# Two biases folded into row 127 of the weights, and the rounding remainder of the hidden layer taken from PSUM

## The chip, the cores and the metric

The kernel runs on 1 core of one Trainium2 chip. The metric is the device time of one execution in microseconds (us). The engines are named as the profile names them: PE is TensorE, ACT is ScalarE, DVE is VectorE, POOL is GpSimd, SP is SyncE (here it only issues DMAs).

## What is computed

One pre-LayerNorm layer on `x` of 8 sequences x 512 tokens x 128 features. First a chunked delta-rule attention with decays (chunk recurrence, triangular solve per chunk). Then a mixture of 8 experts, to which the change belongs:

```python
x = x + ffn(layernorm(x))          # no gain, no bias in the layernorm
probs = softmax(x @ Wr + br)       # router, 8 experts
gate  = probs * keep               # top-p mask, 0.8
h = relu(einsum('bth,ehf->betf', x, W1) + b1[None, :, None, :])
y = einsum('betf,efh->beth', h, W2) + b2[None, :, None, :]
out = einsum('bte,beth->bth', gate, y)
```

A row that comes out of this layernorm sums to zero over its 128 features. So its product with `W1` is the same if one row of `W1` is subtracted from all rows; the subtracted row becomes zero and its place is free.

## The kernel before

Tokens are worked in 8 **slots**, one for each pair (n, h): block n of 128 tokens (4 blocks), half h of the 8 sequences, so 4 tiles of 128 tokens. A head (norms, first attention block, preparation of the weights) comes before the first slot. A slot runs 32 **units** u = 4e + c: expert e, quarter c of its 512 hidden features. Around the units of one slot's expert layer the attention of the two following groups is woven in ("back" and "front"), at fixed unit numbers (tables `FRONT`, `BACK`, `PREP_AT`, `ROUTER_AT`). Every engine has its own hand-written order of instructions, and semaphores join them; an engine that waits holds up all that stands behind in its own order.

What one unit does, and the lines that the prediction speaks of:

- PE `up(u)` (L1433): 3 matmuls, `xp` (the normed rows, transposed) times `w1p`, into PSUM bank 4 or 5 by turns. Both factors are split in a high and a low float16 part, hence 3 products. `up(u)` waits until the bank is free: before, until ACT's high part of unit u - 2 is made (semaphore `hhi`).
- ACT L614: the hidden row relu(PSUM + b1) in float32 into `hf` (which lies in the first 2 experts of `w1f`, so the profile calls it w1f). ACT L618: the same again as float16, `hp` high part. In the units with c = 0, L618 first waits (`dn_ps`) until PE is through with the `down` of expert e - 2, which read the same half of `hp`.
- DVE L1077: the low part, `hf` minus the high part.
- PE `down` (L1420): 12 matmuls of unit u - 5's expert. It stands in PE's order directly behind `up(u)`. The last `down` of expert e - 2 stands behind `up` of unit 4e.
- DVE L1058 (gather): adds a finished `down` to the output rows, gated.

The **preparation** of the next slot's rows is spread over units 19 to 30: DVE statistics (L953, L960), three Newton steps for 1/sqrt, DVE normed rows `xn` (L978, called rk), PE transposes (L1392, unit 24), ACT high part of `xp` (L596), DVE low part (L983, unit 26), PE router matmuls (L1398, unit 27), DVE logits (L989 to L995, behind the low part of unit 28).

In the **head**, ACT squares all weights in pieces (L557, `wsq`) to scale them, then `high_1(e)` writes the float16 high part of `W1`, DVE `split_low(e)` its low part; DVE works two Newton steps at a time (`norms`, L732 to L734) between the attention's products. POOL makes constants, then solves the first triangular blocks (`solve(0, 1)`, 62 small operations), then copies the keys (L401, L393).

```python
act.activation(hf[u % 2], bank[UP[u % 2]][:, :], ACT.Relu, bias=b1s[:, e, c:c + 1],
               scale=H_SCALE).then_inc(m["hf"], 1)
if c == 0:
    act.wait_ge(m["dn_ps"], done(n, h, E, e))
act.activation(hp[e % 2][:, 0, c, :], bank[UP[u % 2]][:, :], ACT.Relu,
               bias=b1s[:, e, c:c + 1], scale=H_SCALE).then_inc(m["hhi"], 1)
```

Of the kernel before, what the change touches and what calls it, by code (L numbers as in the profile page):

```python
# [23 lines left out]
P = 128  # L24
# [9 lines left out]
X_SCALE = 16.0  # L34
H_SCALE = 2.0 ** -6
# [14 lines left out]
def preln_layer(nc, x_in, W_write, W_read, W_alpha, W_beta, A_log, dt_bias, Wr, br, W1, b1, W2, b2, out):  # L50
# [13 lines left out]
    with ctx:  # L64
# [3 lines left out]
        def sem(name):  # L68
# [83 lines left out]
        mr_ = {k: sb("m_" + k, [P, TILES]) for k in ("ve", "r", "q", "mx", "sum", "rs")}  # L152
# [15 lines left out]
        def gq(bk):  # L168
# [24 lines left out]
        b1T_ps, b1T_sb = sem("b1T_ps"), sem("b1T_sb")  # L193
# [261 lines left out]
        def _(act):  # L455
# [3 lines left out]
            assert len(small) == NSMALL - 6  # L459
# [92 lines left out]
            def weight_squares(k, i):  # L552
# [4 lines left out]
                act.activation(squares[k][:, part], w[:, part], ACT.Square,  # L557
                               accum_out=wsq[:, PIECES * k + i:PIECES * k + i + 1]).then_inc(w_squares, 1)
# [104 lines left out]
            pieces(2, 3)  # L663
            for h in range(H):
# [37 lines left out]
        def _(dve):  # L702
# [94 lines left out]
            def weight_bounds():  # L797
# [3 lines left out]
                dve.wait_ge(b1T_sb, 1)  # L801
                for k, t in ((2, wrf[:, :]), (3, b1s[:, :, :].rearrange("p e c -> p (e c)"))):
# [759 lines left out]
```

## Time and profile before

| what | value |
|---|---|
| median of 3 runs | 566.28 us (564.53 to 566.79) |
| the profiled execution, its time | 566.99 us |
| its span, first to last instruction | 565.3 us |
| mean granted clock of PE, 1 is 2.4 GHz | 0.971 |
| busy: PE, ACT, DVE, POOL | 513.6, 424.2, 419.6, 205.9 us |

Busy time is an average over the head and 8 slots. The chain that ended last tells which engine's work sets the end; a table by stretches tells how much of a slot PE stands idle; the timeline of a few units tells which wait ended last. The trace gives start and duration of each instruction; a row with x3 is three of them merged.

### The profile page before, as it was taken

How to read it: one execution, taken by the hardware profiler on the slowest of the kernel's cores; microseconds unless marked ns; L12 is line 12 of the kernel's file. 1: busy time of each engine (PE TensorE's matmuls, PEld its weight loads, DVE VectorE, ACT ScalarE, POOL GpSimd, SP SyncE). 2: the span in 40 equal slices, each digit the busy share in tenths (PEclk: the TensorE clock that was granted, in tenths of full speed). 3: DMA queues.
4: the chain of work that ended last, by engine and by line, in shares of the span. 5: the costliest groups of instructions: out<-in, count | busy, mean ns of one | idle time of the engine just before them, and what ended most of it. 6: DMA issues, size and time to landing. Idle time of an engine off the chain costs nothing.

```text
span 565.3 us, 13673 instructions
## 1 busy us (share of the span) xinstructions
PE 513.6 (91%) x5115; PEld 400.5 (71%) x5115; DVE 419.6 (74%) x1191; ACT 424.2 (75%) x787; POOL 205.9 (36%) x496
## 2 busy tenths in 40 slices
PE   6967978997999899998999799989999899989996
PEld 5857965785688567875788578866787578756775
DVE  5766577788786968777776878686877786778675
ACT  1575549877786689677976798668967797679894
POOL 6028320287048800882068503880088100000000
PEclk8798797999999999999999999999999999999999
DMA  7810000100020001000020002000100000000000
GB/s 220 240 47 1 11 0 1 43 2 1 10 63 1 2 12 43 20 3 10 6 57 1 10 3 63 1 3 10 43 20 2 11 1 20 2 1 2 20 1 20
DMA packets 25201, 14.53 MB, mean 26 GB/s; under 512 B 9608, under 2 KB 23216, under 8 KB 25136
## 3 DMA queue, kind: packets, MB, share of 16 engines
q1 hardware_dynamic: 24784, 13.52, 9.2%
q8 instruction: 40, 0.66, 0.5%
q14 instruction: 25, 0.20, 0.1%
q10 hardware_dynamic: 352, 0.15, 0.1%
HBM read 10.65 MB, written 3.02 MB: 24 GB/s over the span
## 4 chain that ended last, share of the span: by engine, by line
PE 72%; DVE 15%; ACT 7%; issue 4%; DMA 1%; DVEq 0%; ACTq 0%
PE bank L1433 23%; PE bank L1420 22%; DVE hp L1077 6%; PE bank L1300 3%; ACT hp L618 3%; ACT w1f L614 2%; PE bank L1320 2%; PE bank L1338 2%; PE bank L1410 2%; PE bank L1241 1%; PE bank L1214 1%; PE bank L1341 1%; PE bank L1259 1%; PE bank L1322 1%; PE bank L1330 1%
## 5 line engine op out<-in xcount | busy, mean ns | idle before, releaser
L1077 DVE TENSOR_TENSOR hp<-w1f,hp 128x512 f16<-128x512 f32 x256 | 179.0, 699 | 90.1 <-ACT hp L618 89.4
L1420 PEld LDWEIGHTS bank<-w2p,hp 128*128 128x128 f16 x3072 | 192.4, 98 | 71.3 <-issue 10.7
L614 ACT ACTIVATE w1f<-bank,b1s 128x512 f32<-128x512 f32 x256 | 177.6, 694 | 66.1 <-PE bank L1433 59.9
L1420 PE MATMUL bank<-w2p,hp 128*128 128x128 f16 x3072 | 213.5, 219 | 8.1 <-DVE x_all L1058 8.1
L1433 PE MATMUL bank<-xp,w1p 128*128 128x512 f16 x768 | 209.6, 382 | 5.2 <-ACT hp L618 5.1
L618 ACT ACTIVATE hp<-bank,b1s 128x512 f16<-128x512 f32 x256 | 177.0, 691 | 0.0
L1433 PEld LDWEIGHTS bank<-xp,w1p 128*128 128x128 f16 x768 | 67.8, 98 | 43.4 <-ACT hp L618 6.5
L437 POOL TENSOR_TENSOR Yb<-Yb,Yt 128x120 f32<-128x120 f32 (+14 forms) x210 | 85.0, 405 | 16.5
L1058 DVE SCALAR_TENSOR_TENSOR x_all<-bank,gates,x_all 128x128 f32<-128x128 f32 x256 | 87.5, 344 | 3.5 <-PE bank L1420 1.8
L435 POOL TENSOR_TENSOR Yt<-Zb,Yb 128x120 f32<-128x120 f32 (+14 forms) x210 | 83.1, 396 | 16.5
L409 POOL TENSOR_TENSOR x_all<-Qs,x_all 128x512 f32<-128x512 f32 x6 | 7.7, 1282 | 158.2 <-ACT Qs L516 158.2
L1300 PE MATMUL bank<-X,LT 128*128 128x128 f32 x160 | 23.2, 289 | 2.3 <-DVE X L871 1.6
L864 DVE TENSOR_TENSOR Tn<-bank,join 128x512 f32<-128x512 f32 x20 | 13.8, 688 | 12.0 <-PE bank L1300 11.9
L1300 PEld LDWEIGHTS bank<-X,LT 128*128 128x128 f32 x160 | 20.1, 198 | 3.3 <-DVE X L871 2.4
L435 POOL TENSOR_TENSOR Yt<-Zb,unit 128x128 f32<-128x128 f32 x7 | 3.0, 422 | 45.6 <-DMA Zb<-lt_blocks 45.6
L596 ACT ACTIVATE xp<-bank 128x512 f16<-128x512 f32 x8 | 4.8, 597 | 19.1 <-PE bank L1392 19.1
L1392 PE MATMUL bank<-ident,rk 128*128 128x128 f32 x32 | 5.2, 285 | 13.7 <-DVE rk L978 13.7
L546 ACT ACTIVATE XT<-bank 128x512 f32<-128x512 f32 x12 | 7.1, 596 | 12.6 <-PE bank L1306 12.6
L486 ACT ACTIVATE x_all<-x_all,sc_nmr,sc_one 128x128 f32<-128x128 f32 x32 | 16.3, 517 | 0.0
L1214 PE MATMUL bank<-ident 128*128 128x128 f32 x96 | 14.6, 321 | 1.6 <-POOL ident L349 1.6
L1214 PEld LDWEIGHTS bank<-ident 128*128 128x128 f32 x96 | 14.1, 236 | 1.6 <-POOL ident L349 1.6
L871 DVE TENSOR_TENSOR X<-bank,X 128x512 f32<-128x512 f32 x12 | 8.3, 692 | 8.0 <-PE bank L1320 8.0
(210 smaller groups left out, 574.5 us busy)
## 6 DMA issues: line engine op xcount, KB each, us to landing
Zb<-lt_blocks SPq DMA_DIRECT2D x7, 512.0 KB, 4.4
x_all<-in_L_attn_out_dram SPq DMA_DIRECT2D x4, 512.0 KB, 5.6
w1f<-in_L_ffn_W_dram SPq DMA_DIRECT2D x1, 2048.0 KB, 10.7
w2f<-in_L_ffn_W_dram SPq DMA_DIRECT2D x8, 256.0 KB, 6.9
out_dram<-x_all SPq DMA_DIRECT2D x8, 256.0 KB, 2.3
lt_blocks<-LT SPq DMA_DIRECT2D x28, 16.0 KB, 1.5
x_blocks<-Yb SPq DMA_DIRECT2D x7, 64.0 KB, 1.5
XTD<-x_blocks SPq DMA_DIRECT2D x28, 16.0 KB, 1.7
```

The costliest lines, as they stand in the source:

```text
L435: slink(pool.tensor_tensor(Yt[:, :, lo:W], Zb[:, j, lo:W].unsqueeze(1).to_broadcast([P, COLS, W - lo]), y[:, :, j:j + 1].to_broadcast([P, ...
L437: slink(pool.tensor_tensor(Yb[:, :, lo:W], y[:, :, lo:W], Yt[:, :, lo:W], ALU.subtract))
L486: act.activation(xg(n, h)[:, i, :], xg(n, h)[:, i, :], ACT.Identity, scale=col(sc["one"], n, h, i), bias=col(sc["nmr"], n, h, i)).then_inc ...
L614: act.activation(hf[u % 2], bank[UP[u % 2]][:, :], ACT.Relu, bias=b1s[:, e, c:c + 1], scale=H_SCALE).then_inc(m["hf"], 1)
L618: act.activation(hp[e % 2][:, 0, c, :], bank[UP[u % 2]][:, :], ACT.Relu, bias=b1s[:, e, c:c + 1], scale=H_SCALE).then_inc(m["hhi"], 1)
L864: dve.tensor_tensor(Tn[h][:, :, :], tl(bk[0]), join[:, k, :].unsqueeze(1).to_broadcast([P, TILES, P]), ALU.mult).then_inc(a["Tn"], 1)
L1058: ins = dve.scalar_tensor_tensor(xg(n, h)[:, i, :], tl(DOWN[e % 2])[:, i, :], gates[h][:, i, e:e + 1], xg(n, h)[:, i, :], ALU.mult, ALU.add)
L1077: dve.tensor_tensor(hp[e % 2][:, 1, c, :], hf[u % 2], hp[e % 2][:, 0, c, :], ALU.subtract).then_inc(m["hlo"], 1)
L1214: pe.matmul(bank[b][:, 3 * P:4 * P], ident[:, :], ident[:, :], start=True, stop=True)
L1300: ins = pe.matmul(tl(bk[0])[:, i, :], LT[h][:, i, :], X[h][:, i, :], start=True, stop=True)
L1420: ins = pe.matmul(tl(DOWN[e % 2])[:, i, :], hp[e % 2][:, a, c, i * P:(i + 1) * P], w2p[:, w, e, c, :], start=(c == 0 and j == 0), stop=(c ...
L1433: ins = pe.matmul(bank[UP[u % 2]][:, :], w1p[:, w, e, c * P:(c + 1) * P], xp[h][:, a, :, :].rearrange("p t c -> p (t c)"), start=(j == 0), ...
```

## The change

- Row 127 of `W1` is subtracted from rows 0 to 126 by POOL (`base_weights`, 8 subtractions of 127x512 float32; two ahead of `solve(0, 1)`, six behind it), and row 127 is overwritten with `b1` by a DMA that ACT issues in the head (`last_row`). The row is spread over all partitions by four DMAs on SP's queue (2048 KB), between those of `W1` and `W2`. The same is done to `Wr` and `br` (one DVE subtraction).
- Row 127 of the transposed rows `xp` is set once to a constant, so the matmul adds the bias.
- With no bias and no scale left, ACT makes only the high part, and `hf` is gone (256 activations). DVE takes the low part straight from PSUM, max(PSUM, 0) minus the high part. The bank is read last by DVE, so PE's `up(u)` now waits for the low part of unit u - 2 (`hlo`).
- The normed rows `xn` are made by ACT (4 activations with scale and bias from memory), behind one added DVE operation (`nm`), in place of DVE's 4.

```diff
             sp.dma_start(w1f[:, :, :], W1.rearrange("e h f -> h e f")).then_inc(w1_landed, 16)
+            for lo, hi in ((0, 1), (1, 2), (2, 5), (5, E)):
+                sp.dma_start(w1_last[:, LAST_AT[lo]:LAST_AT[lo] + hi - lo, :],
+                             W1[lo:hi, LAST:P, :].rearrange("e a f -> a e f").to_broadcast([P, hi - lo, F])).then_inc(last_landed, 16)
...
+            def base_weights(e):
+
+                pool.tensor_tensor(w1f[0:LAST, e, :], w1f[0:LAST, e, :], w1_last[0:LAST, LAST_AT[e], :],
+                                   ALU.subtract).then_inc(w1_based, 1)
+
+            pool.wait_ge(last_landed, 16 * 4)
+            pool.wait_ge(w_squares, 1)
+            for e in range(2):
+                base_weights(e)
             solve(0, 1)
+            pool.wait_ge(w_squares, PIECES)
+            for e in range(2, E):
+                base_weights(e)
...
+            def last_row():
+
+                act.wait_ge(w_squares, PIECES)
+                act.dma_start(w1f[LAST:P, :, :], b1.rearrange("(a e) f -> a e f", a=1)).then_inc(b1_landed, 16)
+
             def high_1(e):
 
+                act.wait_ge(b1_landed, 16)
+                act.wait_ge(w1_based, 2 if e < 2 else E)
                 act.activation(w1p[:, 0, e, :], w1f[:, e, :], ACT.Copy, scale=wmax[:, 4:5]).then_inc(w1_hi, 1)
...
+                if u == 4:
+                    act.wait_ge(m["cols"], done(n, h))
+                    for i in range(TILES):
+                        last = act.activation(xn[h][:, i, :], xg(n, h)[:, i, :], ACT.Identity, scale=mr_["r"][:, i:i + 1],
+                                              bias=mr_["nm"][:, i:i + 1])
+                    last.then_inc(m["xn"], 1)
...
                     act.wait_ge(m["up_ps"], done(n, h, UNITS, u))
-                    act.wait_ge(m["hlo"], done(n, h, UNITS, u))
-                    if before is None and u < 2:
-                        act.wait_ge(w1_lo, u + 1)
-                    act.activation(hf[u % 2], bank[UP[u % 2]][:, :], ACT.Relu, bias=b1s[:, e, c:c + 1],
-                                   scale=H_SCALE).then_inc(m["hf"], 1)
                     if c == 0:
                         act.wait_ge(m["dn_ps"], done(n, h, E, e))
-                    act.activation(hp[e % 2][:, 0, c, :], bank[UP[u % 2]][:, :], ACT.Relu,
-                                   bias=b1s[:, e, c:c + 1], scale=H_SCALE).then_inc(m["hhi"], 1)
+                    act.activation(hp[e % 2][:, 0, c, :], bank[UP[u % 2]][:, :], ACT.Relu).then_inc(m["hhi"], 1)
...
             pieces(2, 3)
+            last_row()
             for h in range(H):
                 read_keys(1, h)
...
                 if u == 4:
                     prior()
-                    for i in range(TILES):
-                        last = dve.tensor_scalar(xn[h][:, i, :], xg(n, h)[:, i, :], mmv[:, i, 0:1], mr_["r"][:, i:i + 1],
-                                                 ALU.subtract, ALU.mult)
-                    last.then_inc(m["xn"], 1)
+                    dve.scalar_tensor_tensor(r["nm"], mmv[:, :, 0], -1.0, r["r"], ALU.mult, ALU.mult).then_inc(m["cols"], 1)
...
-                    dve.wait_ge(m["hf"], done(n, h, UNITS, u))
-                    dve.wait_ge(m["hhi"], 2 + done(n, h, UNITS, u))
-                    dve.tensor_tensor(hp[e % 2][:, 1, c, :], hf[u % 2], hp[e % 2][:, 0, c, :],
-                                      ALU.subtract).then_inc(m["hlo"], 1)
+                    dve.wait_ge(m["hhi"], done(n, h, UNITS, u))
+                    dve.scalar_tensor_tensor(hp[e % 2][:, 1, c, :], bank[UP[u % 2]][:, :], 0.0, hp[e % 2][:, 0, c, :],
+                                             ALU.max, ALU.subtract).then_inc(m["hlo"], 1)
...
-                    pe.wait_ge(m["hhi"], done(n, h, UNITS, u))
+                    pe.wait_ge(m["hlo"], done(n, h, UNITS, u))
```

ACT's order in units 20 to 24 of the second slot, before (`w1f` is `hf`; bank4 and bank5 are the two PSUM banks):

```order
L614 ACTIVATE w1f<-bank4,b1s 128x512 [waits moe_hlo,moe_up_ps]
L618 ACTIVATE hp1<-bank4,b1s 128x512 [waits moe_dn_ps]
L614 ACTIVATE w1f<-bank5,b1s 128x512 [waits moe_hlo,moe_up_ps]
L618 ACTIVATE hp1<-bank5,b1s 128x512
L614 ACTIVATE w1f<-bank4,b1s 128x512 [waits moe_hlo,moe_up_ps]
L618 ACTIVATE hp0<-bank4,b1s 128x512 [waits moe_dn_ps]
L596 ACTIVATE xp0<-bank3 128x512 [waits moe_xnT_ps]
```

and the same units now:

```order
L641 ACTIVATE hp1<-bank4 128x512 [waits moe_dn_ps,moe_up_ps]
L641 ACTIVATE hp1<-bank5 128x512 [waits moe_up_ps]
L619 ACTIVATE rk0<-x_all,m_nm,m_r 128x128 [waits moe_cols]
L619 ACTIVATE rk0<-x_all,m_nm,m_r 128x128 x3
L641 ACTIVATE hp0<-bank4 128x512 [waits moe_dn_ps,moe_up_ps]
L624 ACTIVATE xp0<-bank3 127x512 [waits moe_xnT_ps]
```

Each pair has become one instruction; in the units with c = 0 that one now carries the wait for `down`, and the normed rows stand in front of unit 24's high part.

POOL's order around its first solve, now:

```order
L397 TENSOR_TENSOR ldU1<-upto,sc_ld 128x512 [waits att0_ldU,ld_ready]
L446 TENSOR_TENSOR w1f<-w1f,w1p 127x512 [waits w_squares,last_landed]
L439 TENSOR_TENSOR Yt<-Zb,unit 128x128 [waits z_in,unit_in]
L441 TENSOR_TENSOR Yb<-Yb,Yt 128x4 [waits solve_link]
L446 TENSOR_TENSOR w1f<-w1f,w1p 127x512 [waits solve_link,w_squares]
L446 TENSOR_TENSOR w1f<-w1f,w1p 127x512 x5
L405 COPY wkx0<-rkT_all 128x516 [waits att0_V_ps,att0_Q_ps,ld_ready,rkT_sb]
```

The rows of L446 are new: two ahead of the solve (rows between that only repeat are left out), six behind it.

## Rows read from the trace of the kernel before

**Rows 1.** The page, part 4: the chain that ended last, by engine.
```profile
PE 72%; DVE 15%; ACT 7%; issue 4%; DMA 1%; DVEq 0%; ACTq 0%
```

**Rows 2.** Busy by stretches, a middle slot, the last: start:end, length, busy by engine, clock.
```profile
273.75:335.10 61.35, 58.08 (x609) 44.82 (x608) 46.79 (x127) 48.74 (x91) 29.55 (x65) 1.00 0.07 18
...
519.00:565.30 46.30, 40.50 (x474) 30.09 (x474) 31.10 (x74) 34.93 (x56) 0.00 (x0) 0.98 0.05 13
```

**Rows 3.** The page, part 5: busy us, mean ns of one, idle before and releaser.
```profile
L1077 DVE TENSOR_TENSOR hp<-w1f,hp 128x512 f16<-128x512 f32 x256 | 179.0, 699 | 90.1 <-ACT hp L618 89.4
...
L614 ACT ACTIVATE w1f<-bank,b1s 128x512 f32<-128x512 f32 x256 | 177.6, 694 | 66.1 <-PE bank L1433 59.9
...
L618 ACT ACTIVATE hp<-bank,b1s 128x512 f16<-128x512 f32 x256 | 177.0, 691 | 0.0
```

**Rows 4.** Timeline of units 28 to 31 of a middle slot: start us, duration us, instruction.
```profile
325.28 0.81 PE L1433 MATMUL bank<-xp,w1p 128*128 128x512 f16 x3
...
325.92 0.83 PE L1420 MATMUL bank<-w2p,hp 128*128 128x128 f16 x12
...
326.79 0.69 ACT L618 ACTIVATE hp<-bank,b1s 128x512 f16<-128x512 f32 x1
...
327.58 0.69 DVE L1077 TENSOR_TENSOR hp<-w1f,hp 128x512 f16<-128x512 f32 x1 [1.46 <-ACT hp L618]
...
327.91 0.81 PE L1433 MATMUL bank<-xp,w1p 128*128 128x512 f16 x3
...
329.12 0.68 DVE L1077 TENSOR_TENSOR hp<-w1f,hp 128x512 f16<-128x512 f32 x1
...
329.23 0.38 PE L1433 MATMUL bank<-xp,w1p 128*128 128x512 f16 x1
```

**Rows 5.** Groups by line and shape: the nearest operations out of PSUM without bias.
```profile
L546 ACT ACTIVATE XT<-bank 128x512 f32<-128x512 f32 x12 | 7.1, 596 | 12.6 <-PE bank L1306 12.6
...
L983 DVE SCALAR_TENSOR_TENSOR xp<-bank,xp 128x512 f16<-128x512 f32 x8 | 5.5, 685 | 1.5 <-ACT xp L596 1.5
```

**Rows 6.** Timeline of the preparation in the same slot, units 19 to 27.
```profile
311.78 0.86 DVE L953 BATCH_NORM_STATS2 mst<-x_all 128x6 f32<-128x128 f32 x4
...
318.51 1.11 DVE L978 TENSOR_SCALAR rk<-x_all,mmv,m_r 128x128 f32<-128x128 f32 x4
...
319.69 0.66 PE L1392 MATMUL bank<-ident,rk 128*128 128x128 f32 x4 [1.87 <-DVE rk L978]
...
325.06 0.36 PE L1398 MATMUL bank<-wrp,xp 128*128 128x16 f16 x8 [0.77 <-DVE xp L983]
```

**Rows 7.** Timeline of the head: ACT's four scaled copies, like the new normed rows.
```profile
56.77 1.63 ACT L486 ACTIVATE x_all<-x_all,sc_nmr,sc_one 128x128 f32<-128x128 f32 x4
```

**Rows 8.** Timeline, a place where POOL and DVE work at once.
```profile
288.82 1.03 POOL L393 TENSOR_TENSOR ldU<-upto,sc_ld 128x512 f32<-128x512 f32 x1
288.94 0.95 DVE L1037 TENSOR_SCALAR gates<-gate,wmax 128x32 f32<-128x32 f32 x1
```

**Rows 9.** One line each: instances, min/median/max ns; POOL 128x512, DVE 128x32.
```profile
L409 POOL TENSOR_TENSOR x_all<-Qs,x_all x6: 1276/1281/1290, 163.5 to 467.8; 128x512 f32<-128x512 f32 x6
...
L1037 DVE TENSOR_SCALAR gates<-gate,wmax x8: 241/718/956, 95.0 to 525.9; 128x32 f32<-128x32 f32 x8
```

**Rows 10.** Timeline of the head: end of ACT's first square, DVE's Newton steps, first X.
```profile
33.65 0.23 ACT L557 ACTIVATION_READ_ACCUMULATOR w2p<-w1f 128x1 f32 x1
...
34.17 0.21 DVE L732 SCALAR_TENSOR_TENSOR s_q<-s_r 128x48 f32<-128x48 f32 x1
...
35.07 0.69 DVE L871 TENSOR_TENSOR X<-bank,X 128x512 f32<-128x512 f32 x1 [0.21 <-PE bank L1320]
```

**Rows 11.** Timeline of the head: a DMA issued by ACT; SP fetches the solve's result.
```profile
1.27 0.59 ACTq L461 DMA_DIRECT2D wof<-in_L_attn_W_read_dram  x1
...
62.66 0.36 SPq L310 DMA_DIRECT2D x_blocks<-Yb  x1
```

**Rows 12.** Page, part 6: one DMA of 2048 KB, issue to landing.
```profile
w1f<-in_L_ffn_W_dram SPq DMA_DIRECT2D x1, 2048.0 KB, 10.7
```

More of the change, by code:

```diff
@@ L33 @@
 TOP_P = 0.8
-X_SCALE = 16.0
-H_SCALE = 2.0 ** -6
+X_SCALE = 2.0
+LAST = P - 1
 FAR = 1e30
@@ L134, in preln_layer @@
         w2words = w2f[:, :, :, :].rearrange("p e c d -> p (e c d)")
-        squares = (w2p[:, :, :, :, :].rearrange("p a e c d -> p (a e c d)").bitcast(F32),
-                   w1p[:, :, :, :].rearrange("p a e f -> p (a e f)").bitcast(F32))
-        hf = [w1f[:, i, :] for i in range(2)]
+        squares = w2p[:, :, :, :, :].rearrange("p a e c d -> p (a e c d)").bitcast(F32)
+        w1_last = w1p[:, :, :, :].rearrange("p a e f -> p (a e f)").bitcast(F32).rearrange("p (s f) -> p s f", f=F)
+        LAST_AT = (0, 4, 1, 2, 3, 5, 6, 7)
         hp = [sb(f"hp{i}", [P, 2, FB, TILES * P], F16) for i in range(2)]
@@ L151, in preln_layer @@
         mmv = sb("mmv", [P, TILES, 2])
-        mr_ = {k: sb("m_" + k, [P, TILES]) for k in ("ve", "r", "q", "mx", "sum", "rs")}
+        mr_ = {k: sb("m_" + k, [P, TILES]) for k in ("ve", "r", "q", "nm", "mx", "sum", "rs")}
         lg = sb("lg", [P, TILES, E])
@@ L458, in _ @@
                      (b1r[:, :], b1.rearrange("e (c p) -> (e c) p", p=P))]
-            assert len(small) == NSMALL - 6
+            assert len(small) == NSMALL - 7
             for dst, src in small:
@@ L468, in _ @@
             act.activation(WoT[:, :], bank[6][:, 0:P], ACT.Copy).then_inc(wT_sb, 1)
-            act.wait_ge(b1T_ps, 1)
-            act.activation(b1s[:, :, :].rearrange("p e c -> p (e c)"), bank[7][:, 0:E * FB], ACT.Copy).then_inc(b1T_sb, 1)
             def keep_rkT(n, h):
@@ L556, in weight_squares @@
                 act.wait_ge(w2_landed if k else w1_landed, 16 * (E if k else 1))
-                act.activation(squares[k][:, part], w[:, part], ACT.Square,
+                if k:
+                    act.wait_ge(w_squares, i + 1)
+                act.activation(squares[:, part], w[:, part], ACT.Square,
                                accum_out=wsq[:, PIECES * k + i:PIECES * k + i + 1]).then_inc(w_squares, 1)
+            def last_row():
+                act.wait_ge(w_squares, PIECES)
+                act.dma_start(w1f[LAST:P, :, :], b1.rearrange("(a e) f -> a e f", a=1)).then_inc(b1_landed, 16)
             def high_1(e):
+                act.wait_ge(b1_landed, 16)
+                act.wait_ge(w1_based, 2 if e < 2 else E)
                 act.activation(w1p[:, 0, e, :], w1f[:, e, :], ACT.Copy, scale=wmax[:, 4:5]).then_inc(w1_hi, 1)
@@ L592, in prep_at @@
             def prep_at(u, n, h):
+                if u == 4:
[4 more added lines that the diff above has]
+                    last.then_inc(m["xn"], 1)
                 if u == 5:
                     act.wait_ge(m["xnT_ps"], done(n, h))
-                    act.activation(xp[h][:, 0, :, :], tl(PREP), ACT.Copy, scale=X_SCALE).then_inc(m["xhi"], 1)
+                    act.activation(xp[h][0:LAST, 0, :, :], tl(PREP)[0:LAST, :, :], ACT.Copy, scale=X_SCALE).then_inc(m["xhi"], 1)
                 if u == 10:
@@ L800, in weight_bounds @@
                 dve.tensor_reduce(wmax[:, 0:2], wsq[:, :].rearrange("p (w i) -> p w i", w=2), AX_X, ALU.max)
-                dve.wait_ge(b1T_sb, 1)
-                for k, t in ((2, wrf[:, :]), (3, b1s[:, :, :].rearrange("p e c -> p (e c)"))):
-                    last = dve.tensor_reduce(wmax[:, k:k + 1], t, AX_X, ALU.max, apply_absolute_value=True)
-                last.then_inc(scale_ready, 1)
+                link(dve.tensor_tensor(wrf[0:LAST, :], wrf[0:LAST, :], wr_last[0:LAST, :], ALU.subtract))
+                dve.tensor_reduce(wmax[0:E * FB, 3:4], b1r[:, :], AX_X, ALU.max, apply_absolute_value=True)
+                dve.tensor_reduce(wmax[:, 2:3], wrf[:, :], AX_X, ALU.max, apply_absolute_value=True).then_inc(scale_ready, 1)
             def weight_tops():
@@ L1097, in _ @@
             dve.memset(wmax[:, :], 0.0).then_inc(scale_ready, 1)
+            for h in range(H):
+                dve.memset(xp[h][P - 32:P, 0, :, :], X_SCALE).then_inc(one_set, 1)
+                dve.memset(xp[h][P - 32:P, 1, :, :], 0.0).then_inc(one_set, 1)
             statistics(0)
```

36 lines of the change are left out of this document (17 added, 19 removed).

## The prediction

> **What bounds the kernel.** I read first the chain that ended last [rows 1]: 72% PE, 15% DVE, 7% ACT. PE is the bound, so what the change frees on ACT counts only where PE waits. The table by stretches gives how much that is: a middle slot lasts 61.35 us, and PE is busy 58.08 us of it [rows 2]. So at most 3.3 us a slot can be had. The group list shows what goes: 256 activations of L614, 177.6 us of ACT, and DVE idle for 89.4 us in front of L1077, released by ACT [rows 3]. That looks large, but it is idle time of an engine that is not the bound. The question is therefore who holds PE in a slot, and the timeline answers it in two places: the PSUM bank's handover from unit to unit [rows 4], and the preparation of the next rows [rows 6].
>
> **Handover of the bank, units with c = 1 to 3.** A unit pair takes 327.91 - 325.28 = 2.63 us of PE [rows 4]; the bank must be free by then. Now: `up` ends after 0.81, ACT starts 0.04 later, works 0.60 (a Copy out of PSUM without bias took 596 ns; with bias 691, the upper bound [rows 3, 5]), DVE starts 0.10 later (326.79 + 0.69 to 327.58), works 0.69 (L983, the same form out of PSUM, 685 ns, where L1077 now takes 699 [rows 3, 5]), and PE starts some 0.06 after it. Sum 2.30: hidden, with 0.33 to spare. If that cover went, each unit would lose what lies above 2.63.
>
> The Trainium skill has a rule against this: "VectorE: DVE Perf Modes", section on the TRN2 errata, gives a DVE operation a fixed 120 cycles with its source in PSUM and 58 in SBUF, 0.065 us more at 0.96 GHz. The rows show no such surcharge (685 ns against 699), so the sum goes by the rows; by the rule each low part would be 0.065 us longer, about as much as in the third rival below.
>
> **Units with c = 0.** Here ACT must wait for `down`, which stands behind `up` on PE. Now it ends at 325.92 + 0.83 = 326.75, and L618 starts at 326.79 [rows 4]. Before, L614 filled that wait and L618 itself freed the bank. Now the one activation starts there: 326.79 + 0.60 + 0.10 + 0.69 + 0.06 = 328.24, and PE wants the bank at 327.91: **0.33 late**. It counts only where no attention work stands between the two `up`s: units 20 and 28 in a middle slot (at 0, 4, 8, 12, 16, 24 there is such work), and 0, 4, 16, 20, 24, 28 in the last slot. Behind the low part of unit 28 DVE does the logits; from one low part to the next are 329.12 - 327.58 = 1.54 us. So the next starts at 327.49 + 1.54 = 329.03, ends at 329.72, and PE's next `up` starts at 329.78 instead of 329.23: the slot is 0.55 late in all.
>
> **Preparation.** DVE's chain runs from 311.78 (statistics) to 318.51 (normed rows), and PE waits for it 1.87, later 0.77 us [rows 6]. In front of 311.78 stands a low part that waited for ACT's second pass; without L614 it is some 0.6 earlier. But unit 20 has c = 0: its low part comes only 0.3 earlier than now, and the chain keeps just that. Then `nm` adds 0.2, and ACT's four rows take 1.63 [rows 7] against DVE's 1.11 [rows 6], with a handover of 0.05. That is 0.2 + 0.05 + 0.52 = 0.77 later; 0.3 (low part of unit 20) and about 0.15 (a wait for ACT at unit 22 that goes) come off it. So the transposes come 0.3 later than 319.69. From there to the router matmuls ACT's single pass saves one activation, 0.69 at most, so 325.06 becomes about 324.7: **0.35 won**. With the 0.55 lost behind it a middle slot is 0.2 longer, 5 x 0.2 = +1.0. First slot: its opening units are bound by ACT and DVE, one pass of ACT less gains 0.5, its preparation 0.2: -0.7. Seventh slot: no front attention, one more bare unit: +0.3.
>
> **Last slot.** Four late handovers in its second half, 4 x 0.33 = +1.3; in its first half DVE already held PE, I take +0.1. The very last low part comes one activation earlier, -0.7 (L614 [rows 3]), and only `down`s follow. Together +0.7.
>
> **Head.** ACT issues one DMA in front of the read keys: 0.59 [rows 11] at most, nothing at least; I take +0.6, since the chain runs through ACT there. ACT's normed rows before the first slot: +0.2. POOL's subtractions are the large unknown. One such operation takes 1.28 us [rows 9]. Where POOL's 1.03 us operation ran to 289.85, a DVE operation of 241 ns started at 288.94 and ended at 289.89 [rows 8, 9]: it ended when POOL's did. The first two subtractions start when the first square is summed, 33.88, and end at about 36.4; three dependent Newton operations of DVE begin at 34.17 and stand in DVE's order before the X of 35.07 [rows 10]. If each waits for POOL, as at 288.94, X is done about 2.2 later (two POOL operations, then the last two steps), and all that follows in the head with it; if none, 0. I take +2.0, since the operations are of the nearer kind (two inputs from SBUF). The Trainium skill, "Trainium Architecture — The Big Picture", section on what this means for kernel authors, calls the port that DVE and GpSimd share an exclusive lock; by that rule it is the 2.2. The other six run behind the solve, from 62.7 [rows 11] for 6 x 1.28 = 7.7 us, beside three or four such DVE operations: 0 to 2.2, I take +0.5. The row's DMA of 2048 KB holds up what is queued behind it, among it the solve's input, by at most the 10.7 us of its like [rows 12]; I take 3. Covers: the solve's result is wanted only in unit 12 of the first slot, some 40 us later, and `high_1(2)`, which needs all eight subtractions, has some 4 us before the normed rows follow it on ACT. If that cover were gone, each us more would be a us of time. The other small edits (one DMA more, four memsets, a subtraction of 127x8, `b1s` gone) lie beside waits for the first rows and cost nothing. Head: 0.6 + 0.2 + 2.0 + 0.5 = +3.3.
>
> **Sum.** +1.0 - 0.7 + 0.3 + 0.7 + 3.3 = +4.6 on the profiled execution's 566.99: 571.6. It lies 0.7 above the median of the runs, so I forecast **570.9** against 566.28, slower by 0.8%. A measurement of this kernel can tell about 0.5% from no change, 2.8 us. The forecast's own range: without the two POOL terms 568.4; with both at their upper end, and activations of 0.69, 575.
>
> **Rivals.**
> 1. *POOL doesn't hold DVE in the head.* Then +4.6 - 2.5 = +2.1: 568.4, no change. It decides from the point where the three Newton steps end before the second subtraction does. Against it: [rows 8].
> 2. *PE's waits go.* Faster: the waits at the transposes and the router matmuls (1.87 and 0.77 a slot [rows 6]) end because ACT is no longer the one that DVE waits for (89.4 us [rows 3]). If two thirds of them go in seven slots, -12; with half of the head's cost, +1.7, and the late handovers, +2, it is 558. It decides for this if the low part of unit 20 doesn't wait for `down`, or if the four rows on ACT take under 1.1. Against it: both are in-order facts of the code, and the prices are of the nearest rows.
> 3. *The activation stays dear.* If ACT's one pass takes 0.69 as with the bias [rows 3], not 0.60, each handover is 0.09 longer. Five of them in the preparation's chain and behind bare units lose 0.45 a slot: 8 slots, +3.6, 574.5. For it: reading PSUM and writing 128x512 is the larger part of both forms. Against it: the 596 ns of the same size without bias [rows 5].
>
> **Chances.** Forecast 0.50 (568.4 to 575), rival 1 0.22, rival 2 0.22, rival 3 0.06. Of rival 2 about 0.02 gains less than 2.8 us. Of rival 1 a part lies above 569.1, of the forecast as much below; they cancel. So faster by over 0.5% 0.20, within 0.24, slower 0.56. The range leaves out the far half of rival 2 and little above: 560.0 to 575.5.
>
> **What would show it.** Right: in units with c = 0 and no attention, PE stands some 0.3 us between `down` and `up`, released by DVE's low part; the router matmuls no longer wait 0.77; the normed rows on ACT take 1.6; in the head X after the first Newton steps comes 2 us later, with DVE operations that end with POOL's. Wrong: no wait of PE for low parts in the last slot (handover cheaper), the first slot starting no later than before (POOL harmless), or PE waiting for low parts in units of every kind (low part dearer than 1 us).

## The result, and the profile after

The changed kernel takes 573.25 us (median of 4 runs, 572.78 to 575.18) against 565.4 us (median of 4 runs of the kernel before, one more than in the table above): ratio 1.0149, 95% interval 1.012 to 1.0177. It is slower by 1.5% (1.4% by the two medians alone); forecast were 570.9 and 0.8%. The profiled execution took 573.53 us, its span is 571.8 us against 565.3.

The chain that ended last in the changed kernel, by engine (page, part 4), against [rows 1]:

```profile
PE 68%; DVE 11%; ACT 5%; issue 2%; ACTq 0%; DVEq 0%
```

PE is still the bound. The groups of the page's part 5 (busy us, mean ns of one, idle before, releaser):

```profile
L641 ACT ACTIVATE hp<-bank 128x512 f16<-128x512 f32 x256 | 153.0, 599 | 206.9 <-PE bank L1450 132.1
L1092 DVE SCALAR_TENSOR_TENSOR hp<-bank,hp 128x512 f16<-128x512 f32 x256 | 175.8, 687 | 89.4 <-ACT hp L641 88.7
...
L1450 PE MATMUL bank<-xp,w1p 128*128 128x512 f16 x768 | 212.4, 386 | 8.5 <-DVE hp L1092 7.3
```

The 177.6 us of L614 are gone, and the remaining pass is 599 ns instead of 691 [rows 3]: ACT works 267.7 us, 156.5 less. Yet DVE's low part waits for ACT as long as before (88.7 us, 89.4 before), and PE waits for it. So the prices of the handover were forecast well (0.60 and 0.69). ACT's freed time as such says nothing about the total: it counts only where PE waited for ACT.

Where the time went is seen when both spans are cut at the start of each slot's router matmuls (us; the stretch named "slot 1" ends with the matmuls prepared in the first slot):

| kernel | head | slot 1 | 2 | 3 | 4 | 5 | 6 | 7 | last |
|---|---|---|---|---|---|---|---|---|---|
| before | 79.30 | 64.29 | 58.78 | 61.35 | 61.34 | 61.36 | 61.21 | 58.45 | 59.22 |
| changed | 85.57 | 62.01 | 56.85 | 61.47 | 61.13 | 61.13 | 62.70 | 60.12 | 60.82 |
| difference | +6.27 | -2.28 | -1.93 | +0.12 | -0.21 | -0.23 | +1.49 | +1.67 | +1.60 |

So the head loses 6.3, the first two slots win 4.2, and the last three lose 4.8. Four views tell why.

**The last slot: the handover in units with c = 0.** Timeline of units around such a unit (start us, duration, instruction, idle before and releaser):

```profile
547.02 0.81 PE L1450 MATMUL bank<-xp,w1p 128*128 128x512 f16 x3
...
547.67 0.83 PE L1437 MATMUL bank<-w2p,hp 128*128 128x128 f16 x12
...
548.60 1.19 ACT L641 ACTIVATE hp<-bank 128x512 f16<-128x512 f32 x2 [1.45 <-PE bank L1437]
...
549.23 0.69 DVE L1092 SCALAR_TENSOR_TENSOR hp<-bank,hp 128x512 f16<-128x512 f32 x1 [1.10 <-ACT hp L641]
...
549.98 0.82 PE L1450 MATMUL bank<-xp,w1p 128*128 128x512 f16 x3 [0.16 <-DVE hp L1092]
```

ACT stands until `down` (L1437) is through, works 0.60, DVE 0.69, and `up` starts at 549.98. Two units earlier `up` began at 547.02, and two bare units take 2.63 [rows 4]: it is 0.33 late, as worked out. (The idle time shown is only 0.16, because the ends of matmuls are modelled and the one before it is drawn longer.) In the stretch named "last" there are nine such waits for a low part. Seven stand behind units of the last slot with c = 0 (0, 4, 8, 16, 20, 24, 28); one, at 514.13, belongs to unit 28 of the seventh slot, which this stretch still holds; one, at 545.69, is the unit behind such a late one.

**The preparation of a middle slot**, timeline, against [rows 6]:

```profile
320.49 0.16 DVE L997 SCALAR_TENSOR_TENSOR m_nm<-mmv,m_r 128x4 f32<-128x4 f32 x1
...
320.69 1.65 ACT L619 ACTIVATE rk<-x_all,m_nm,m_r 128x128 f32<-128x128 f32 x4 [2.04 <-DVE m_nm L997]
...
322.39 0.66 PE L1409 MATMUL bank<-ident,rk 128*128 128x128 f32 x4 [2.17 <-ACT rk L619]
...
327.03 0.36 PE L1415 MATMUL bank<-wrp,xp 128*128 128x16 f16 x8
```

PE waits 2.17 us for the rows instead of 1.87: 0.30 more, the forecast figure. The wait of 0.77 at the router matmuls is gone. A third wait of a middle slot is gone too, that of `down` for a gather, which the kernel before had:

```profile
313.04 0.83 PE L1420 MATMUL bank<-w2p,hp 128*128 128x128 f16 x12 [0.64 <-DVE x_all L1058]
```

**PE's clock behind that wait.** Stretches of 2 us in slots 6 and 7 (length, busy by engine, granted clock, DMA share, GB/s), and the transposes of slot 6:

```profile
444.00:446.00 2.00, 1.41 (x6) 1.07 (x7) 0.94 (x2) 1.28 (x4) 0.00 (x0) 0.65 0.03 8
446.00:448.00 2.00, 2.00 (x15) 1.45 (x14) 0.35 (x2) 0.94 (x2) 0.00 (x0) 0.50 0.00 0
...
506.00:508.00 2.00, 2.00 (x15) 1.57 (x14) 1.24 (x4) 0.77 (x2) 0.00 (x0) 0.51 0.00 0
508.00:510.00 2.00, 2.00 (x16) 1.43 (x15) 0.55 (x1) 0.60 (x1) 0.00 (x0) 0.64 0.00 0
```

```profile
444.60 1.11 PE L1409 MATMUL bank<-ident,rk 128*128 128x128 f32 x4 [2.17 <-ACT rk L619]
```

Behind the waits of slots 6 and 7 PE runs at half clock, 1.2 instead of 2.4 GHz, for some 3.4 us; the transposes take 1.11 instead of 0.66. In the kernel before no preparation is followed by such a stretch, and in the changed kernel the same wait of 2.17 in slots 1 to 5 is followed by none.

**The head: POOL and DVE.** Timeline, POOL's subtractions and DVE's operations beside them, against [rows 10]:

```profile
34.30 2.50 POOL L446 TENSOR_TENSOR w1f<-w1f,w1p 127x512 f32<-127x512 f32 x2 [11.34 <-ACT w2p L572]
...
34.45 1.19 DVE L755 SCALAR_TENSOR_TENSOR s_q<-s_r 128x48 f32<-128x48 f32 x1
35.67 1.18 DVE L756 TENSOR_TENSOR s_q<-s_q,s_v 128x48 f32<-128x48 f32 x1
36.89 0.21 DVE L757 SCALAR_TENSOR_TENSOR s_r<-s_q,s_r 128x48 f32<-128x48 f32 x1
37.13 0.69 DVE L891 TENSOR_TENSOR X<-bank,X 128x512 f32<-128x512 f32 x1
...
68.55 7.85 POOL L446 TENSOR_TENSOR w1f<-w1f,w1p 127x512 f32<-127x512 f32 x6 [0.18 <-POOL Yb L441]
...
69.07 0.78 DVE L792 TENSOR_SCALAR s_z<-s_z,dtb 128x24 f32<-128x24 f32 x1
69.88 1.22 DVE L793 SCALAR_TENSOR_TENSOR s_n<-s_z 128x48 f32<-128x48 f32 x1
71.03 1.27 DVE L794 TENSOR_SCALAR sc_mb<-s_z 128x24 f32<-128x24 f32 x1
72.22 1.82 DVE L917 SCALAR_TENSOR_TENSOR w1p<-w1f,wmax,w1p 128x512 f16<-128x512 f32 x1
73.97 0.68 DVE L912 TENSOR_TENSOR x_all<-bank,x_all 128x512 f32<-128x512 f32 x1
...
80.43 1.08 PE L1409 MATMUL bank<-ident,rk 128*128 128x128 f32 x4 [3.12 <-ACT rk L619]
```

The Newton operations that took 0.21 take 1.19 and 1.18; X begins at 37.13 instead of 35.07. Behind the solve four more operations of DVE that read only SBUF are held, while the two that read PSUM (X, x_all) keep their length. Nor is every operation on SBUF alone held: the statistics that follow keep their 0.87 us beside the last subtractions. They start at 74.79 instead of 71.07. PE then stands 3.12 us and runs at half clock behind that (the transposes take 1.08).

### The profile page after: what moved, and what is told of

The parts are those of the page before. It is cut to its first block, busy times and chain, and to the rows that moved or that the text cites. A ratio compares the mean times of both kernels' runs of the same rounds, so it can differ in the third digit from the quotient of the medians.

```text
span 571.8 us, 13004 instructions
## 1 busy us (share of the span) xinstructions
PE 525.7 (92%) x5114; PEld 405.5 (71%) x5114; DVE 414.3 (72%) x1171; ACT 267.7 (47%) x562; POOL 176.0 (31%) x504
## 4 chain that ended last, share of the span: by engine, by line
PE 68%; DVE 11%; ACT 5%; issue 2%; ACTq 0%; DVEq 0%
PE bank L1450 25%; PE bank L1437 24%; DVE hp L1092 5%; ACT hp L641 3%; PE bank L1317 2%; ACT rk L619 2%; PE bank L1427 2%; DVE x_all L1074 1%; PE bank L1355 1%; PE bank L1339 1%; PE bank L1337 1%; PE bank L1347 1%; PE bank L1358 1%; PE bank L1409 1%; PE bank L1258 1%
## 5 line engine op out<-in xcount | busy, mean ns | idle before, releaser
L641 ACT ACTIVATE hp<-bank 128x512 f16<-128x512 f32 x256 | 153.0, 599 | 206.9 <-PE bank L1450 132.1
L1092 DVE SCALAR_TENSOR_TENSOR hp<-bank,hp 128x512 f16<-128x512 f32 x256 | 175.8, 687 | 89.4 <-ACT hp L641 88.7
L1437 PEld LDWEIGHTS bank<-w2p,hp 128*128 128x128 f16 x3072 | 194.4, 99 | 61.8 <-issue 4.5
L1450 PE MATMUL bank<-xp,w1p 128*128 128x512 f16 x768 | 212.4, 386 | 8.5 <-DVE hp L1092 7.3
L1437 PE MATMUL bank<-w2p,hp 128*128 128x128 f16 x3072 | 214.9, 220 | 0.5 <-DVE x_all L1074 0.4
L1450 PEld LDWEIGHTS bank<-xp,w1p 128*128 128x128 f16 x768 | 66.1, 99 | 55.8 <-DVE hp L1092 18.6
L441 POOL TENSOR_TENSOR Yb<-Yb,Yt 128x120 f32<-128x120 f32 (+14 forms) x210 | 69.1, 329 | 16.4
L439 POOL TENSOR_TENSOR Yt<-Zb,Yb 128x120 f32<-128x120 f32 (+14 forms) x210 | 63.1, 301 | 16.5
L619 ACT ACTIVATE rk<-x_all,m_nm,m_r 128x128 f32<-128x128 f32 x32 | 13.2, 482 | 16.3 <-DVE m_nm L997 16.3
L1409 PEld LDWEIGHTS bank<-ident,rk 128*128 128x128 f32 x32 | 3.9, 159 | 19.7 <-ACT rk L619 16.4
```

The costliest lines, as they stand in the source:

```text
L439: slink(pool.tensor_tensor(Yt[:, :, lo:W], Zb[:, j, lo:W].unsqueeze(1).to_broadcast([P, COLS, W - lo]), y[:, :, j:j + 1].to_broadcast([P, ...
L441: slink(pool.tensor_tensor(Yb[:, :, lo:W], y[:, :, lo:W], Yt[:, :, lo:W], ALU.subtract))
L619: last = act.activation(xn[h][:, i, :], xg(n, h)[:, i, :], ACT.Identity, scale=mr_["r"][:, i:i + 1], bias=mr_["nm"][:, i:i + 1])
L1092: dve.scalar_tensor_tensor(hp[e % 2][:, 1, c, :], bank[UP[u % 2]][:, :], 0.0, hp[e % 2][:, 0, c, :], ALU.max, ALU.subtract).then_inc(m["hl ...
L1409: ins = pe.transpose(tl(PREP)[:, i, :], xn[h][:, i, :], ident[:, :])
L1437: ins = pe.matmul(tl(DOWN[e % 2])[:, i, :], hp[e % 2][:, a, c, i * P:(i + 1) * P], w2p[:, w, e, c, :], start=(c == 0 and j == 0), stop=(c ...
```

## Experiments

Each is compared with the kernel before on the same chip: its medians were 564.66 (experiments 1 to 4), 564.61 (5, 8, 9 and the first kernel of 6) and 566.41 us (7 and the second kernel of 6). Stretches are cut as in the table above.

**1. The normed rows on DVE again.**

```diff
-                        last = act.activation(xn[h][:, i, :], xg(n, h)[:, i, :], ACT.Identity, scale=mr_["r"][:, i:i + 1],
-                                              bias=mr_["nm"][:, i:i + 1])
...
-                    dve.scalar_tensor_tensor(r["nm"], mmv[:, :, 0], -1.0, r["r"], ALU.mult, ALU.mult).then_inc(m["cols"], 1)
+                        last = dve.tensor_scalar(xn[h][:, i, :], xg(n, h)[:, i, :], mmv[:, i, 0:1], mr_["r"][:, i:i + 1],
+                                                 ALU.subtract, ALU.mult)
```

> The changed kernel (573.25 us) with one part undone: DVE makes the four normed rows again, and the added operation nm goes. Theory: PE's wait at the transposes (2.17 us a slot) is set by the chain of the normed rows, and the two places where PE runs at half clock behind that wait (444.6 to 448 and 506 to 509.3 us) exist only because of it. Then the rows come 0.77 us earlier in each slot, the wait falls to about 1.4, the router matmuls still don't wait, and the half clock in both places goes: 573.25 - 8 x 0.77 - 3.2 = about 564, at least under 567. Rival: what is won at the transposes is lost again at the router matmuls, as in the kernel before (0.77 there), and the half clock comes where it likes: 572 or more.

Measured: 565.14 us, ratio 1.0004 (0.9986 to 1.0023); 8 us below the changed kernel. The transposes of a middle slot:

```profile
318.95 0.66 PE L1406 MATMUL bank<-ident,rk 128*128 128x128 f32 x4 [1.45 <-DVE rk L992]
```

The wait fell to 1.45, a middle slot to 60.4 (one of four 60.7), and no stretch at half clock is left from the second slot up to the closing `down`s. So the normed rows on ACT cost 0.7 us in each slot directly, and more through the clock.

**2. Without POOL's subtractions.**

```diff
-                act.wait_ge(w1_based, 2 if e < 2 else E)
+                act.wait_ge(last_landed, 16 * 4)
...
-            for e in range(2):
-                base_weights(e)
             solve(0, 1)
-            pool.wait_ge(w_squares, PIECES)
-            for e in range(2, E):
-                base_weights(e)
```

> The changed kernel without POOL's eight subtractions; the row's DMAs stay. It leaves out subtracting row 127 from the first weights. Theory: POOL holds DVE twice in the head, the Newton steps at 34.45 and 35.67 (1.19 and 1.18 us instead of 0.21) and four operations from 69.07 (0.78, 1.22, 1.27, 1.82 instead of 0.24, 0.21, 0.17, 0.74). Without them those rows are short again, PE's wait of 3.12 before the first transposes is gone, and with the second stretch alone the head is 3.5 to 5 us shorter: 568 to 570. Rival: the head is longer because of the DMAs and of the stretches at half clock, and POOL's work is paid by idle time: 572 to 573.

Measured: 565.81 us, ratio 1.0025 (0.9999 to 1.0051); 7.4 less than the changed kernel, where 3 to 5 were expected. The head is 78.10 us: not 3.5 to 5 shorter but 7.5, and 1.2 shorter than before the change (where the 1.2 comes from, no run shows apart). The operations behind the solve, timeline:

```profile
66.86 0.24 DVE L785 TENSOR_SCALAR s_z<-s_z,dtb 128x24 f32<-128x24 f32 x1
67.13 0.21 DVE L786 SCALAR_TENSOR_TENSOR s_n<-s_z 128x48 f32<-128x48 f32 x1
67.25 0.17 DVE L787 TENSOR_SCALAR sc_mb<-s_z 128x24 f32<-128x24 f32 x1
67.34 0.75 DVE L910 SCALAR_TENSOR_TENSOR w1p<-w1f,wmax,w1p 128x512 f16<-128x512 f32 x1
```

They are short again. The added DMAs are all still there, so they cost the head nothing that can be seen; the subtractions, with what follows from them, cost all of it. The clock is part of it: PE's wait behind them, and the half clock that follows, go too (mean granted clock of the head 0.87 against 0.80). Behind the head the two drops of the clock are still two, but they now stand in slots 1 and 2 and no longer in 6 and 7.

**3. A third buffer for the quarter c = 0.**

```diff
+        hq = sb("hq", [P, 2, TILES * P], F16)
+        def hid(n, h, e, a, c):
+            g = (n * H + h) * E + e
+            if c == 0 and g % 3 == 2:
+                return hq[:, a, :]
+            return hp[g % 3 if c == 0 else e % 2][:, a, c, :]
...
-                    if c == 0:
-                        act.wait_ge(m["dn_ps"], done(n, h, E, e))
+                    if c < 2:
+                        act.wait_ge(m["dn_ps"], done(n, h, E, e) - (1 if c == 0 else 0))
```

> The changed kernel with a third buffer for the quarter c = 0 of the hidden layer, so that the high part of c = 0 waits for the down of three experts back, not two. Theory: the 0.33 us by which up is late in bare units with c = 0 (nine in the last slot, three in the seventh, one or two in the others) comes from that wait alone. The waits of up for the low part vanish, the last slot is 60.82 - 9 x 0.33 = 57.9, the seventh 1.0 shorter, the others 0.3 to 0.6: 566.5 to 568.5. Rival: the one pass and the low part in a row are too slow for the bank in any unit (or the gathers take the place), so the waits move to other units: 572 to 573.

Measured: 568.86 us, ratio 1.0065 (1.0035 to 1.0095), just above the range expected. Slots 5, 6 and the last (stretch, length, busy by engine, clock, DMA share, GB/s), and the transposes behind which slot 5's clock fell:

```profile
331.01:392.76 61.75, 59.56 (x608) 45.90 (x608) 44.68 (x124) 29.30 (x62) 22.19 (x65) 0.97 0.07 18
392.76:452.87 60.11, 57.92 (x608) 44.80 (x608) 44.49 (x124) 29.30 (x62) 20.63 (x63) 1.00 0.07 18
...
510.98:568.20 57.22, 52.93 (x623) 39.56 (x620) 41.45 (x102) 22.33 (x39) 0.00 (x0) 0.99 0.04 11
```

```profile
386.48 1.12 PE L1416 MATMUL bank<-ident,rk 128*128 128x128 f32 x4 [2.16 <-ACT rk L626]
```

The last slot went from 60.82 to 57.22, more than 9 x 0.33 = 3.0, and in it `up` waits for no low part any more. That the late handover comes from `down` is shown. But the clock now falls behind six of the seven preparations (not in slot 6), with the same wait of 2.16 to 2.18 at each. A middle slot with full clock takes 60.11, one with the drop 61.75: the drop costs 1.65, and hides most of the gain.

**4. The two passes and the old handover, with the folded biases.**

```diff
+                    act.activation(hf[u % 2], bank[UP[u % 2]][:, :], ACT.Relu).then_inc(m["hf"], 1)
+                    if c == 0:
+                        act.wait_ge(m["dn_ps"], done(n, h, E, e))
                     act.activation(hp[e % 2][:, 0, c, :], bank[UP[u % 2]][:, :], ACT.Relu).then_inc(m["hhi"], 1)
...
+                    dve.tensor_tensor(hp[e % 2][:, 1, c, :], hf[u % 2], hp[e % 2][:, 0, c, :],
+                                      ALU.subtract).then_inc(m["hlo"], 1)
...
-                    pe.wait_ge(m["hlo"], done(n, h, UNITS, u))
+                    pe.wait_ge(m["hhi"], done(n, h, UNITS, u))
```

> The changed kernel with the hand-over of the kernel before: ACT makes the hidden row in float32 and its high part (without bias now), DVE subtracts the two from SBUF, up waits for the high part. The folding of the biases and ACT's normed rows stay. Theory: the head keeps its 6 us, the first and the second slot lose again the 2.3 and 1.9 us that one pass less of ACT gave, and the last slot gets its 3 us of late hand-overs back; the normed rows now stand in a fuller queue on ACT, up to 0.7 later a slot: 572 to 578. Rival: the loss of the changed kernel lies in the hand-over: 566 to 568.

Measured: 575.82 us (573.01 to 579.32 in 4 runs; the profile is of the one that took 573.01), ratio 1.0215 (1.015 to 1.028). The head stays at 85.67; slots 1 and 2 are 64.17 and 58.14, 2.2 and 1.3 us longer than in the changed kernel; the last slot is 58.65, 2.2 less than with the new handover. The transposes of slots 1 and 3, and the 2 us behind each:

```profile
143.13 0.66 PE L1416 MATMUL bank<-ident,rk 128*128 128x128 f32 x4 [3.33 <-ACT rk L620]
...
264.55 0.66 PE L1416 MATMUL bank<-ident,rk 128*128 128x128 f32 x4 [2.69 <-ACT rk L620]
```

```profile
143.13:145.13 2.00, 2.00 (x13) 1.44 (x14) 0.95 (x2) 1.77 (x4) 1.61 (x6) 0.72 0.00 0
264.55:266.55 2.00, 2.00 (x20) 1.54 (x21) 0.96 (x2) 2.00 (x5) 0.00 (x0) 1.00 0.11 33
```

In slot 1 the clock falls behind the transposes, which it does not there in the changed kernel. From them to the router matmuls are 6.71 us against 4.90 there, in slot 2 without a drop 5.20 against 4.64. So some 1.3 of the 2.2 us are the clock's, and the one pass is worth about 0.9 us in slot 1 and 1.3 in slot 2. In slots 2 to 7 the wait at the transposes is 2.34 to 2.69 us, longer than in the changed kernel, and no drop follows. The new handover is a gain in the opening slots and a loss in the bare one.

**5. Third buffer and rows on DVE together** (edits 1 and 3).

> The changed kernel with both the third buffer for the quarter c = 0 and the normed rows on DVE. With the third buffer alone a middle slot took 60.11 us where PE kept its full clock (slot 6) and 61.75 to 61.78 where it fell to half behind the wait at the transposes (five of the seven later slots). Theory: the half clock hangs on that wait's length; with the rows on DVE the wait is shorter by 0.77, no drop is left behind the head, and the two gains add: 568.9 - 5 x 1.65 - 7 x 0.7 = about 555.7, 554 to 558. Rival: the drops come with any wait at that place, and only the 0.7 a slot is won: 563 to 565.

Measured: 554.64 us, ratio 0.9827 (0.9792 to 0.9862). Slots 3 to 6 take 59.39 each, at full clock. The gains add up.

**6. Matmuls in PE's wait.** On the kernel of experiment 3:

```diff
                 if u == 5:
+                    if (n, h) != (0, 0):
+                        spin(14, PREP)
                     pe.wait_ge(m["xn"], done(n, h))
```

> The kernel with the third buffer, plus 14 matmuls of 128x128 in PE's order ahead of the transposes of each slot but the first, whose results are overwritten (14 x 0.116 = 1.6 us, less than the wait of 2.17 that stands there, so that they should end before the rows come). Theory: PE's idle time at that place is what brings the half clock behind it. The drops go, the wait for the rows stays as it is: 568.9 - 5 x 1.65 = about 560.6, 559 to 562. Rival: the drops have another cause (the load of PE over a longer stretch, or chance): 568 to 570, and the added matmuls cost something if the wait is shorter than they.

Measured: 566.61 us, ratio 1.0036 (1.0015 to 1.0056): only 2.2 less, between the two expectations. The added matmuls of a middle slot, and that slot's stretch:

```profile
259.90 3.34 PE L1239 MATMUL bank<-ident 128*128 128x128 f32 x28
```

```profile
206.76:267.66 60.90, 60.88 (x636) 47.91 (x636) 44.69 (x124) 29.30 (x62) 22.20 (x65) 1.00 0.07 18
```

No preparation is followed by a drop any more. But the 14 matmuls are 28 records and took 3.34 us, 1.2 more than the wait; I had taken the price of a record for that of a matmul. A slot takes 60.90, 0.8 above 60.11. So the same with seven:

> The kernel with the third buffer, with 7 instead of 14 matmuls ahead of the transposes. Fourteen took 3.34 us (each is two records of 0.12), 1.0 more than the wait; seven take 1.67 and end inside it. Theory: the half clock behind that place comes from PE's idle time there. With seven the drops stay away as with fourteen and the overrun is gone: a middle slot takes 60.1 us, all 568.9 - 5 x 1.65 = about 560.6, 559.5 to 563. Rival: the fourteen kept the clock up only because no idle time at all was left; with 0.5 us idle some drops come back: 564 to 568.

Measured: 560.36 us, ratio 0.9916 (0.9888 to 0.9945). The wait that is left is 0.55, all middle slots take 60.11 or 60.12 at full clock:

```profile
320.20 0.66 PE L1418 MATMUL bank<-ident,rk 128*128 128x128 f32 x4 [0.55 <-ACT rk L626]
```

The rows come no earlier, nothing else changed, and 8.5 us are gone: without PE's idle time there, the half clock does not come. (That idle time alone does not always bring it, as experiment 4 shows.)

**7. The same seven matmuls in the changed kernel.**

> The changed kernel with the same 7 matmuls ahead of the transposes of every slot but the first, nothing else. Theory: the two drops of the clock that the changed kernel has behind its first slots (in slots 6 and 7, 1.6 us each) come from the idle time there, and seven matmuls inside the wait take them away without any other effect: 573.25 - 3.2 = about 570, 569 to 571. Rival: the drops were chance and no other kernel shows them at that place: 573.

Measured: 571.14 us, ratio 1.0099 (1.0061 to 1.0137), 0.1 above the range expected. Slots 6 and 7 are 61.08 and 58.65 instead of 62.70 and 60.12, slots 2 to 5 as they were: the drops cost the changed kernel 3.1 us (head and slot 1 of this execution are 1.2 longer, so that its span is only 1.8 shorter).

**8. The subtractions on DVE, in its idle time.**

```diff
+                if (k, part) == (2, 1):
+                    base_weights(0)
...
+                    read_keys(2, 0)
+                    for e in (1, 2, 3):
+                        base_weights(e)
...
+                    lengths(1)
+                    base_weights(4)
+                    base_weights(5)
...
             split_low(0)
+            base_weights(6)
+            base_weights(7)
             gates_in(1)
```

> The changed kernel with the eight subtractions made by DVE instead of POOL (0.69 us each), in DVE's order ahead of operations for which it waits on PE or ACT in the head (one before the third Tn, three before the third X, two before the fifth Tn, two before the gate logits). Theory: the subtractions cost only because they hold DVE where it is on the chain, 1.28 us each; in DVE's idle time they are nearly free. The head is 79 to 81 us, not 85.6: 573.25 - 5.5 = 566 to 569 (the two drops of the clock in slots 6 and 7 can stay). Rival: 8 x 0.69 = 5.5 us of DVE stand on the chain as POOL's did: 572 to 574.

Measured: 565.4 us, ratio 1.0007 (0.9989 to 1.0024). The head is 77.88: the same eight subtractions, on the engine that they had held, cost nothing there. (Here the clock fell in slots 1 and 2, and not in 6 and 7.)

**9. All three edits** (1, 3 and 8).

> All three edits on the changed kernel: third buffer for c = 0, normed rows on DVE, the eight subtractions on DVE in its idle time. Theory: the gains add up: 555.7 - 5.5 = about 550, 548 to 553, below the kernel before (564.7) by 2 to 3%. Rival: DVE, busy with the rows and the subtractions, becomes the bound in the head and in the first slot: 556 or more.

Measured: 546.42 us (545.88 to 549.22), ratio 0.9679 (0.9647 to 0.9712): 3.2% faster than the kernel before. The measured gains add up: 554.64 less the 7.85 of experiment 8 is 546.8. The head is 76.53; a middle slot and the last:

```profile
252.80:312.19 59.39, 57.92 (x607) 44.78 (x608) 45.55 (x127) 27.77 (x58) 22.18 (x65) 1.00 0.07 18
...
486.89:544.10 57.21, 52.94 (x620) 39.58 (x620) 41.49 (x102) 22.20 (x38) 0.00 (x0) 1.00 0.04 11
```

PE is busy 57.92 of 59.39 us; the clock is full from the second slot to the end of the last one's units. Folding the biases is a good change once the three things that it brought along are put elsewhere.

## Why the prediction was right, and where it was off

The sign, most of the mechanisms and the range held; the sum was too small, +4.6 against +6.5 on the profiled execution. That it came so near is in part luck, for larger errors cancel in it: the head cost 3.0 us more than forecast, slots 6 and 7 cost 2.7 more (the clock) and the last slot 0.9 more, while the first two slots gave 3.7 more and slots 3 to 5 together 0.9 more.

- **Handover, units with c = 0** ("0.33 late"): exact, and experiment 3 shows its cause. The four of the last slot's second half came, and the unit behind one of them was late too; but in its first half, taken at 0.1, DVE does not hold PE and three more are late, and the stretch holds one of the seventh slot, nine in all. Last slot +1.6 instead of +0.7; the 0.7 won at its end came (PE's wait before the closing `down`s is 0.42 instead of 1.17). A dearer low part out of PSUM, as the Trainium skill has it ("VectorE: DVE Perf Modes", section on the TRN2 errata), is not seen: 687 ns against 699 [rows 3].
- **Preparation**: transposes 0.3 later, as forecast. From their start to the router matmuls it is 4.64 instead of 5.37, 0.73 less, where 0.65 was forecast. What I left out is that PE also waited 0.64 us a slot at `down` for a gather (the row at 313.04 above); that wait is gone. So the middle slots 4 and 5 are 0.2 shorter, not 0.2 longer.
- **First and second slot**: forecast -0.7 and +0.2, measured -2.28 and -1.93. "One pass of ACT less gains 0.5" was mis-sized; by experiment 4 it is about 0.9 in the first slot, when the clock's share is taken off, and 1.3 in the second. Treating the second slot as a middle one was an error: the time in it in which PE is not busy fell from 4.2 to 2.4 us. What makes up the rest of the first slot's 2.28 no run shows apart.
- **Head, first two subtractions**: taken at 2.0; the two held operations are 0.98 and 0.97 longer, and X is 2.06 later (0.28 of it was lost before).
- **Head, the other six**: taken at 0.5, bounded by 2.2, measured 3.72 - 0.81 = 2.9 (how late DVE is behind them less how late before). This term of the head's sum was the one mis-sized. The bound was that of two subtractions; but each of four operations in a row met another one, and 4 x some 0.9 = 3.7, less idle time of DVE that stood there before.
- **The clock** was no term of the sum at all. Behind the longer wait before the first slot PE ran at half clock: from the transposes to the first router matmuls 5.14 us instead of 2.90, 2.2 lost; in slots 6 and 7 it is 3.1 (experiment 7). Against it, X's 2.06 had shrunk to 0.81 when the gate logits came; in between, PE's half clock lay elsewhere (about 38 to 52 us instead of 45 to 48 and 55 to 62). That this is why it shrank is my reading, no run shows it apart.
- **ACT's DMA** (0.6) **and the row's DMA** cost nothing that can be seen: in experiments 2 and 8 they remain, and the head is shorter than before. POOL's solve did start 5.4 later (43.74 instead of 38.31, I took 3), released by the DMA of its input; without the subtractions, in experiment 2, it starts no earlier (44.86). Its result was still in time.
- **Rivals.** The first (POOL doesn't hold DVE) fell with the rows of the head. The second was half right: two of the waits did go, but the transposes' grew, because the low part of unit 20 and the rows on ACT stood where the code has them. The third (activation of 0.69) fell: 599 ns.

What stays open: why the clock falls behind some of the waits of 2.17 us and not behind others of the same length, nor behind the longer ones of experiment 4. That without idle time there no drop comes is shown (experiments 6 and 7); which slots it hits was not predicted by any run.

## What to carry to other kernels

Before work is moved to an idle engine, ask three things of its rows: who waits for the moved step (ACT's rows were 0.5 us slower and stood on PE's path), which in-order wait it inherits (the one remaining pass took over the wait for `down`), and what it shares with its neighbour (POOL's 1.28 us subtraction holds a DVE operation of 0.2). A wait of the bound engine can cost more than its length, since its clock may fall behind it; a few dummy matmuls inside the wait show in one run how much. And a change that loses by its parts can win once they are moved: here 1.5% slower became 3.2% faster.

## What the hardware showed that I had not expected

- **Half clock behind waits of two microseconds.** At the transposes of slots 1 to 7 a wait of 2.16 to 2.21 us was followed by a drop in two cases of seven in the changed kernel and in each of experiments 2 and 8, and in six of seven with the third buffer, at 1.5 to 1.7 us each (slots 6 and 7 in experiment 7, and six slots in experiment 6). A wait of 1.44 to 1.51 was followed by one in none of 21 (experiments 1, 5, 9), of 0.55 to 0.62 in none of 14 (experiments 6 and 7, with seven matmuls). Length alone does not decide: in experiment 4 the wait of 3.33 is followed by a drop and the six of 2.34 to 2.69 are not, and in the kernel before the seven of 1.79 to 2.62 are not. These counts are of one profiled execution of each kernel.
- **The low part from PSUM makes POOL faster.** POOL's solve steps of the changed kernel, page part 5:

```profile
L441 POOL TENSOR_TENSOR Yb<-Yb,Yt 128x120 f32<-128x120 f32 (+14 forms) x210 | 69.1, 329 | 16.4
...
L439 POOL TENSOR_TENSOR Yt<-Zb,Yb 128x120 f32<-128x120 f32 (+14 forms) x210 | 63.1, 301 | 16.5
```

and of the kernel before:

```profile
L437 POOL TENSOR_TENSOR Yb<-Yb,Yt 128x120 f32<-128x120 f32 (+14 forms) x210 | 85.0, 405 | 16.5
L435 POOL TENSOR_TENSOR Yt<-Zb,Yb 128x120 f32<-128x120 f32 (+14 forms) x210 | 83.1, 396 | 16.5
```

The same 420 operations are 19 and 24% shorter. In experiment 4 the low part reads two operands from SBUF again, and they are long again:

```profile
L442 POOL TENSOR_TENSOR Yb<-Yb,Yt 128x120 f32<-128x120 f32 (+14 forms) x210 | 83.5, 398 | 16.5
L440 POOL TENSOR_TENSOR Yt<-Zb,Yb 128x120 f32<-128x120 f32 (+14 forms) x210 | 81.7, 389 | 16.4
```

POOL is there busy 28.68 us in slot 3, with the new low part 22.09. So DVE and POOL hold each other up in both directions. The Trainium skill, "SBUF — State Buffer", section "SBUF: two separate sides", says that GpSimd shares a pair of ports with a DVE operation that runs in a two-port mode or (if the GpSimd operation reads SBUF) has two SBUF inputs, and that whichever starts first has the pair for its whole instruction. The rows of the head agree: the two held Newton operations end at 35.64 and 36.85, within 0.1 us of the ends of the two subtractions, and the operations out of PSUM (X 0.69, x_all 0.68) were not held.
